# The down projection in three token groups with a zigzag over weight slabs, instead of two halves

### What is the reference?

```python
x = _layernorm(x + _L0_attn_ref(x, ...), axis=-1)
# FFN: g, u: (tokens, 5632); down_w: (2048, 5632)
hdn = jax.nn.silu(g) * u
out = jnp.einsum('ti,hi->th', hdn, down_w) * down_s
x = _layernorm(x + out, axis=-1)   # needs all 2048 columns of a token
```

### Which lines change?

The two halves of token tiles, [0..3] and [4..7], become three groups: [0..3], [4, 5, 6] and [7]. The slab order alternates: 0 to 7, then 7 to 0, then 0 to 7, and a slab that is still in its buffer from the end of the group before is not loaded again. The number of slab loads becomes 8 + 6 + 6 = 20, from 16. The second layernorm is planned after each group, so for 4, 3 and 1 tiles. The matmuls, evictions and stores are the same in number and shape.

```diff
--- before.py
+++ after.py
@@ -918,18 +918,24 @@
                     o_free[sl] = B.m(so)
 
                 o_free_v = [0, 0]
-                for half in range(2):
-                    for dc8 in range(8):
+                parts = [[0, 1, 2, 3], [4, 5, 6], [7]]
+                resident = {}
+                for pi_, tss in enumerate(parts):
+                    order = list(range(8)) if pi_ % 2 == 0 else list(range(7, -1, -1))
+                    for dc8 in order:
                         bi = dc8 % 2
                         sd = "sd%d" % bi
-                        md = B.dma("gpsimd",
-                                   (lambda dc8, bi: lambda e: e.dma_start(
-                                       out=dstr[bi][:],
-                                       in_=dT_r[:, :, dc8*256:(dc8+1)*256]))(dc8, bi),
-                                   sd, [("pe", dstr_free[bi])])
-                        for tsl in range(4):
-                            ts = half * 4 + tsl
-                            ps = tsl % 2
+                        if resident.get(bi, (None,))[0] == dc8:
+                            md = resident[bi][1]
+                        else:
+                            md = B.dma("gpsimd",
+                                       (lambda dc8, bi: lambda e: e.dma_start(
+                                           out=dstr[bi][:],
+                                           in_=dT_r[:, :, dc8*256:(dc8+1)*256]))(dc8, bi),
+                                       sd, [("pe", dstr_free[bi])])
+                            resident[bi] = (dc8, md)
+                        for ts in tss:
+                            ps = ts % 2
                             sff = "sff%d" % ps
                             for it in range(IT):
                                 B.op("tensor",
@@ -955,11 +961,11 @@
                                       in_=ffns[:, ps, :]))(dc8, ts, ps),
                                   sff, [("ve", mv_f)])
                             fst[ps] = B.m(sff)
-                            if dc8 == 7:
+                            if dc8 == order[-1]:
                                 ffn_tile_mark[ts] = ("sff%d" % ps, fst[ps])
                         dstr_free[bi] = B.m("pe")
-                    for tsl in range(4):
-                        plan_ln2(half * 4 + tsl)
+                    for ts in tss:
+                        plan_ln2(ts)
                 B.op("sync", None, [("so0", B.m("so0")), ("so1", B.m("so1"))], ())
                 B.emit()
```

### What did one profiled run look like?

One profiled execution on the slowest core, in us unless ns is written; L12 is line 12 of the kernel. 1 busy time (PEld: TensorE's weight loads), 2 busy tenths in 40 slices (PEclk: granted clock), 3 DMA queues, 4 the chain that ended last, 5 costly groups with the idle time before them and its releaser, 6 DMA issues. The chain is left out here.

```text
span 2179.0 us, 19424 instructions; the slowest of 8 cores (2136.5 to 2179.0 us)
## 1 busy us (share of the span) xinstructions
PE 1476.7 (68%) x7854; PEld 778.2 (36%) x7854; DVE 324.2 (15%) x486; ACT 212.2 (10%) x284; POOL 195.5 (9%) x206
## 2 busy tenths in 40 slices
PE   0676559954544444515999999999987797059930
PEld 0222224421211121202444444444436686058730
DVE  0000001011533333210111111111110001210013
ACT  0010000100222222200100111111100000100001
POOL 1000000000000000020111111111110100000000
PEclk9876779965877777857999999999988998579975
DMA  8633674045122222268888778777759999669933
GB/s 105 86 47 54 77 97 68 10 77 96 49 68 68 68 68 68 59 115 97 78 78 78 77 72 79 76 76 75 75 62 137 143 146 166 182 121 142 156 116 135
DMA packets 341410, 198.52 MB, mean 91 GB/s; under 512 B 201820, under 2 KB 329032, under 8 KB 336201
## 3 DMA queue, kind: packets, MB, share of 16 engines
q0 software_dynamic: 304544, 134.23, 53.0%
q1 hardware_dynamic: 36778, 63.06, 9.5%
HBM read 293.73 MB, written 29.36 MB: 148 GB/s over the span
## 5 line engine op out<-in xcount | busy, mean ns | idle before, releaser
L936 PE MATMUL dnps<-dstr,hT 128*128 128x256 bf16 x2816 | 327.1, 282 | 135.5 <-DVE ffns L944 78.6
L766 PE MATMUL gups<-x1T,gstr 128*128 128x512 bf16 x1408 | 320.2, 381 | 60.8 <-DMA x1T<-x1bd 60.8
L936 PEld LDWEIGHTS dnps<-dstr,hT 128*128 128x128 bf16 x2816 | 283.7, 101 | 180.2 <-issue 139.5
L776 PE MATMUL gups<-x1T,ustr 128*128 128x512 bf16 x1408 | 318.3, 379 | 0.0
L766 PEld LDWEIGHTS gups<-x1T,gstr 128*128 128x128 bf16 x1408 | 138.2, 98 | 229.0 <-issue 64.2
L776 PEld LDWEIGHTS gups<-x1T,ustr 128*128 128x128 bf16 x1408 | 137.7, 98 | 166.2
L341 PE MATMUL kps<-xch,wk_sb 128*128 128x512 bf16 x512 | 128.5, 418 | 96.1 <-DMA xch<-xT 49.2
L477 PE MATMUL scps<-kT,qsT 128*128 128x512 bf16 x256 | 75.3, 440 | 119.3 <-DVE scores L486 115.9
L791 DVE SCALAR_TENSOR_TENSOR hT<-gups,us_col,silu 128x512 bf16<-128x512 f32 x88 | 66.1, 751 | 601.2 <-PE gups L776 601.2
L359 PE MATMUL vps<-wv_sb,xch 128*128 128x512 bf16 x512 | 121.0, 401 | 12.2 <-DMA wv_sb<-wvT 12.2
L561 PE MATMUL zpn<-vv,aT_sb 128*128 128x512 bf16 x256 | 75.5, 454 | 63.8 <-ACT aT_sb L550 63.8
(11 more groups left out here) (98 smaller groups left out, 633.4 us busy)
## 6 DMA issues: line engine op xcount, KB each, us to landing
dstr<-dTd POOLq DMA_DIRECT2D x16, 2816.0 KB, 25.8
gstr<-gTd POOLq DMA_DIRECT2D x44, 512.0 KB, 6.9
ustr<-uTd POOLq DMA_DIRECT2D x44, 512.0 KB, 9.0
xch<-xT POOLq DMA_DIRECT2D x8, 2048.0 KB, 26.5
wq4b<-wq POOLq DMA_DIRECT2D x16, 512.0 KB, 9.2
masks<-msk SPq DMA_DIRECT2D x8, 1024.0 KB, 8.6
Pq<-prj POOLq DMA_DIRECT2D x16, 512.0 KB, 6.6
xqp<-xq SPq DMA_DIRECT2D x32, 256.0 KB, 4.3
```

What stands on the lines that cost most here:

```text
L766: (lambda bi, tch, gsl, ct: lambda e: e.matmul(gups[:, gsl, :], gstr[bi][:, ct, :], x1T[:, ct, tch*512:(tch+1)*512], start=(ct == 0), stop ...
L776: (lambda bi, tch, usl, ct: lambda e: e.matmul(gups[:, usl, :], ustr[bi][:, ct, :], x1T[:, ct, tch*512:(tch+1)*512], start=(ct == 0), stop ...
L936: (lambda bi, ts, ps, it: lambda e: e.matmul(dnps[ps][:, 0:256], hT[:, it, ts*128:(ts+1)*128], dstr[bi][:, it, :], start=(it == 0), stop=( ...
```

### What were the times without the change?

| | before |
|---|---|
| median of 2 runs | 2180.97 us (2178.13 to 2183.8) |
| profiled execution, its own time | 2180.67 us |
| its span, slowest core (core 7) | 2179.0 us |
| spans of the 8 cores | 2136.5 to 2179.0 us |
| PE busy over the span | 1476.7 us (68%) |
| down-projection matmuls (x2816) | 327.1 us busy; PE idle before them 135.5 us |
| of that idle time, ended by VectorE's eviction / by the slab's DMA | 78.6 / 56.9 us |
| slab loads | x16, 2816.0 KB each |
| VectorE: residual add, row sum, final scaling of layernorm 2 | 18.3, 18.3, 10.8 us, x8 each |

### Did it help?

Slower: a run takes 4.9% more time than it did.

The changed kernel takes 2282.59 us at the median, against 2174.05 us for the kernel before on the same chip. Some executions of any kernel here are longer because the cores of one die show a lower granted clock, and all ratios leave those out. The ratio is 1.049, with a 95% interval of 1.0462 to 1.0517: slower by about 107 us by the ratio, and by 108.5 between the medians. The profiled execution has a span of 2285.4 us (core 6).

What follows compares the result with a forecast made beforehand. Slab traffic and VectorE's order bound the down stage: second group to 2073 to 2088, layernorm to 2132 to 2147, last tile's loads to 2253 to 2285, final layernorm and store to 2277 to 2309; predicted 2290 us, range 2250 to 2325.

Steps and rivals of the forecast that it cites:

- The price of a slab: Down stage: each slab load priced at 21 to 24 us of the queues, which are full while the weights stream.
- The smaller second group: Second group: six loads at 21 to 24 us cost more than three tiles' matmuls (16 us a slab); ends 2073 to 2088.
- The layernorm: After the second group: three layernorm tiles at 19.5 us hold VectorE 59 us, moved, not hidden; tail shrinks to one tile.
- The term that was left out: First group and its layernorm: claimed unchanged, matmuls ending at 1833 and VectorE back to evictions at 1920.
- The way to no loss: Down stage: slabs arrive as fast as used, 11 loads under 14 us, end about 2157 us; within 2% 0.03, faster 0.02.

### Why was the prediction right, and which of its terms were off?

**The main cause of the slowdown is the extra pass over the down weights for one token tile, and that pass is paced by its slab loads.** In the changed kernel the third group takes 120.2 us, with TensorE busy for 46 of 121 us and a DMA share of 1.06. With its six loads left out and all else kept, the kernel took 2192.24 us instead of 2282.59, and the ratio to the kernel before fell from 1.049 to 1.009: 87 us of the 107 us lost. The group itself fell to 41.4 us.

In the mean over the 8 cores of the profiled executions the down stage, from its first matmul to the end, went from 541.5 to 642.2 us. The new pass adds 120.1 us and takes only 15.3 off the second group. A second hold, the time from a group's last eviction to the first matmul after the layernorm, adds 67.8 us. The tail, from the last eviction to the end, gives back 60.3, and the first hold 10.9.

**The price of a slab.** The prediction took 21 to 24 us a slab and wrote the third group as 6 us of matmuls, one landing of 26 us, four more slabs and the last matmuls. The change's last five slabs landed in 103.9 us, 20.8 each. The prediction's sum for the group was 121 to 138 us and it took 120.2 (116.0 to 124.0 over the 8 cores), so the low end was the right one. A slab is read as 5632 x 256 f32, 5.77 MB, so 20.8 us is 277 GB/s of reads. The Trainium skill, "DMA: Bandwidth & Descriptors", section "Bandwidth", gives about 358 GB/s as a core's share of HBM when both cores of a pair stream. By it a slab would be an estimated 16 us and five of them some 80 us; the trace does not agree, and the measured 20.8 us and 103.9 us decide.

**The smaller second group.** The prediction said that six loads would cost more than three tiles' matmuls, so that taking one tile of four out of the second group would save little. Its sum was 152 to 167 us. The group went from 175.3 to 166.4 us on the slowest cores and from 175.5 to 160.2 in the mean over all 8, a saving of 15 us, although a tile's eight groups are some 42 us of matmuls (8 x 5.3). This held, and it is why the new pass is so dear: most of the work taken out stood under the loads, and put into a pass of its own it stands behind new ones.

**The layernorm.** The prediction said that the tail would shrink from four tiles to one and that the other three would be moved, not hidden. The tail fell from 82.8 to 25.7 us and a hold of 67.7 us appeared ahead of the third group. The term was mis-sized: 59 us predicted, 67.7 measured, because the one slab load under it slowed the layernorm's own loads of the residual (10.8, 13.6 and 9.3 us); without that load they took 7.8, 8.8 and 8.8 us, and the hold was 59.4 us. The hold is the second cost, and a smaller one than its length. With the three tiles spread through the third group the kernel took 2261.59 us, ratio 1.038, only 25 us better: slabs and layernorm then shared the queues (the last five slabs took 25.4 us each in place of 20.8), and one load went out 26 us late. How much each of the two cost was not separated. The Trainium skill says in "DMA: Bandwidth & Descriptors", section "Issuing engines are not separate DMA queues", that transfers from different issuing engines run on the same 16 DMA engines and interleave. The trace agrees: the slabs come from GpSimd's queue, the layernorm's loads from SyncE's, and each took longer beside the other, by the numbers just given.

**The term that was left out.** The prediction said that the first group and its layernorm do not change, and kept the hold at 87 us, as if loads that run under it were free. It fell to 80.6 us (from 91.9 to 81.0 in the mean over the 8 cores), since the reuse took two loads away from beside it. Reuse alone, in two halves, made the kernel 0.5% faster (2161.6 us, ratio 0.9953), with the hold at 80.5 us. Grouping alone, with every slab loaded again, gave a ratio of 1.06. So the change is a loss of 6% from the grouping, less 1.1% from the reuse. A load saved under the layernorm was worth about 5 to 6 us (10 us for two, with an interval of 2 to 18; 24 us for four), against 20.8 us for an exposed one.

**Why the total landed so close.** The forecast of 2290 us was 7 us above the measured 2282.59. Counted from the first matmul of the down stage, the prediction's sum was 629 to 661 us, and the stage took 646.6 us on the slowest core. Part of that closeness is luck: the first hold was 7 us shorter than predicted, the second 9 us longer, the third group at its low end and the second, on this core, at its high end.

**The way to no loss.** It did not happen: it asked for slabs in under 14 us, and the fastest of 20 took 20.4 us. Its sum was also not sound. An end at 2157 us leaves some 39 us for the third group, which asks for that group's five open loads at about 6 us each, not 14; at 14 us each the group alone would be some 81 us and the end near 2199. And the second group's end near 2035 counts 44 matmuls at 4.8 us, where the prediction's own 16 us a slab gives 2049.

**What remains.** Without the third group's loads the kernel is still 0.9% slower than before. With the layernorm spread as well it is at 1.0017 (0.9985 to 1.0049): even with six of its 20 loads gone and its layernorm overlapped, the grouping only draws level.

One thing the runs did not try. The PSUM tile is chosen by token tile (`ps = ts % 2`), so the third group, which has one token tile, uses one of the two. In the second hold TensorE therefore runs one group of 44 matmuls where it runs two in the first, slab 1 stays in its buffer, and slab 3's load goes out only behind the hold, at 2147.69 us. Choosing the PSUM tile by slab in this group should let one more load run under the layernorm, which no run shows; what that is worth is open.

### What carries over to other kernels?

The pass over streamed weights cost what its loads cost and not what its matmuls did, so cutting off a small last group saved tail work once and paid for a pass of weights: here 57 us of tail against 120 us of pass and 68 us of hold. Before counting saved loads, look where the saved ones ran; a load under a stretch that waits for something else was worth only the contention it caused. And work that is "hidden" under a DMA-bound pass is not hidden if it brings transfers of its own.

### What did the runs show of the hardware that was not expected?

A load was issued late wherever two loads in a row went to the same buffer. In the change the eighth and ninth loads both go to the second buffer, because slabs 7 and 6 are reused between them. The tenth load's buffer was free at 1927.7 us, and it went out at 1936.9, as the ninth landed. GpSimd's rows of the change:

```profile
1912.87 2.08 POOL L932 DMA_DIRECT2D dstr<-dTd  x1 [129.94 <-PE dnps L942]
1936.94 2.08 POOL L932 DMA_DIRECT2D dstr<-dTd  x1 [21.98 <-issue]
```

The same delay stands on all 8 cores of the change and of every kernel here that keeps resident slabs, and twice where the layernorm is spread through the third group and its slabs are loaded (the second time 26 us). It is absent on all cores with every slab loaded. In other places a load was issued 5.7 us after the one before with both in flight, so two loads at once are possible. No run isolated the cause, and it stays open. Nor do the runs show that it cost time in the second group: on the slowest cores that group took 166.4 us with the late load and 157.2 with every slab loaded, but over the 8 cores both kernels took 154 to 167 us, with means of 160.2 and 160.1.

TensorE's granted clock in the starved third group was 0.67, a mix of its levels of 1.2 and 2.4 GHz, and 44 matmuls took 6.3 to 7.6 us, after waits of 9 to 27 us for a slab. Without the loads the clock was 0.95 and they took 4.98 us. Over the seven groups behind the hold that is some 10 us of matmul time (45.79 against 36.26 us), which the loads cover.
